# Spectral convolution: each double unit's transposes moved into the double unit that uses them

**Profiler page.** One profiled execution on the slowest core, in us unless ns is written; L12 is line 12 of the kernel. 1 busy time (PEld: TensorE's weight loads), 2 busy tenths in 40 slices (PEclk: granted clock), 3 DMA queues, 4 the chain that ended last, 5 costly groups with the idle time before them and its releaser, 6 DMA issues.

```text
span 2487.0 us, 112483 instructions
## 1 busy us (share of the span) xinstructions
PE 2121.1 (85%) x47589; PEld 1552.8 (62%) x47589; DVE 1505.9 (61%) x2311; ACT 1434.0 (58%) x2501; POOL 575.6 (23%) x525
## 2 busy tenths in 40 slices
PE   5666767677665589999999999999999999999988
PEld 1332323233454277777778777777787787787766
DVE  0000000000277878888888888888888888888844
ACT  2232323233487667766767666676676676777733
POOL 0000000000100533333333333333333333333300
PEclk8998889888888599999999999999999999999989
DMA  9999999999642169999999999999999999999978
GB/s 394 420 420 421 420 420 420 421 420 421 213 97 54 68 233 338 343 329 341 335 331 340 336 331 342 329 346 327 334 341 334 330 345 329 343 340 340 345 276 330
DMA packets 163746, 820.53 MB, mean 330 GB/s; under 512 B 64787, under 2 KB 65293, under 8 KB 65293
## 3 DMA queue, kind: packets, MB, share of 16 engines
q1 hardware_dynamic: 163164, 818.76, 88.0%
q0 software_dynamic: 432, 0.21, 0.1%
HBM read 550.69 MB, written 268.44 MB: 329 GB/s over the span
## 4 chain that ended last, share of the span: by engine, by line
PE 55%; DMA 28%; issue 6%; DVE 6%; ACT 4%; SPq 1%; ACTq 0%; DVEq 0%; POOL 0%; POOLq 0%
DMA ring<-in_x 28%; PE bank L561 16%; PE bank L523 15%; PE bank L551 7%; PE bank L532 6%; PE bank L386 6%; DVE ring L907 2%; PE bank L419 2%; PE bank L402 2%; DVE brest L892 1%; DVE ring L897 1%; ACT ring L229 1%; SPq L249 1%; SPq L304 1%; ACT spec L216 1%
## 5 line engine op out<-in xcount | busy, mean ns | idle before, releaser
L342 POOL COPY copies<-spec 124x504 bf16 (+1 forms) x512 | 563.8, 1101 | 1139.9 <-PE bank L532 987.5
L907 DVE TENSOR_TENSOR ring<-bank,ring 128x512 f32<-128x512 f32 x1024 | 659.7, 686 | 269.3 <-PE bank L561 268.1
L719 ACT COPY xt<-bank 128x512 f32<-128x512 f32 x1024 | 607.8, 594 | 291.3 <-PE bank L523 255.0
L523 PE MATMUL bank<-ident,ring 128*128 128x128 f32 x4096 | 646.3, 280 | 48.9 <-DMA ring<-in_x 33.9
L561 PE MATMUL bank<-w_two,xt 64*64 64x64 f32 x32768 | 597.9, 221 | 5.8 <-issue 5.6
L561 PEld LDWEIGHTS bank<-w_two,xt 64*64 64x64 f32 x32768 | 526.7, 135 | 117.5 <-issue 117.5
L523 PEld LDWEIGHTS bank<-ident,ring 128*128 128x128 f32 x4096 | 473.5, 141 | 142.8 <-issue 55.9
L386 PE MATMUL bank<-ring,dft_h 128*32 128x512 f32 x2048 | 300.2, 721 | 195.7 <-DMA ring<-in_x 162.0
L729 ACT CAST b<-brest 126x512 bf16<-126x512 f32 x512 | 317.0, 619 | 240.0 <-DVE brest L892 240.0
L198 DVE COPY spec<-bank 128x336 f32<-128x336 f32 x64 | 47.7, 745 | 607.6 <-PE bank L402 602.6
L892 DVE SCALAR_TENSOR_TENSOR brest<-b,part,bank 126x512 f32<-126x512 bf16 x512 | 380.3, 743 | 39.5 <-ACT b L724 35.8
(11 more groups left out here) (46 smaller groups left out, 642.7 us busy)
## 6 DMA issues: line engine op xcount, KB each, us to landing
ring<-in_x SPq DMA_DIRECT2D x512, 1024.0 KB, 9.1
out_y<-ring SPq DMA_DIRECT2D x256, 1024.0 KB, 4.8
ring<-in_k_re SPq DMA_DIRECT2D x20, 320.0 KB, 3.8
ring<-in_k_im SPq DMA_DIRECT2D x20, 320.0 KB, 4.7
dft_w<-in_t_w SPq DMA_DIRECT2D x1, 160.0 KB
inv_w<-in_t_iw POOLq DMA_DIRECT2D x1, 124.0 KB, 8.2
ident<-in_t_id SPq DMA_DIRECT2D x1, 64.0 KB
inv_h<-in_t_ih POOLq DMA_DIRECT2D x1, 63.0 KB, 10.6
```

The source lines that it names most:

```text
L342: pool.tensor_copy(dst, src).then_inc(copies_in, 1)
L523: last = pe.transpose(bank[half][:, P * q:P * (q + 1)], ring[:, at:at + P], ident[:])
L719: act.copy(xt[:, d % 2, half * UNIT:(half + 1) * UNIT], bank[half][:]).then_inc(xt_in, 1)
L907: dve.tensor_tensor(x_unit, sub(bank[2 + u % 4][:], 0, [[1, UW], [UW, C]]), x_unit, ALU.add).then_inc(added, 1)
```

**Timings so far.**

| What | Value |
|---|---|
| Time, median of 3 runs | 2479.97 us (2475.45 to 2484.44) |
| Profiled execution: its own time / its span | 2488.79 us / 2487.0 us |
| Mean granted TensorE clock | 0.942 |
| 940 to 2300 us: TensorE busy | 1323.36 of 1360 us, granted clock 1.00 |
| 940 to 2300 us: VectorE / ScalarE busy | 1138.50 / 949.14 us |
| 940 to 2300 us: DMA share | 0.93, 336 to 337 GB/s |
| 2400 to 2487 us: TensorE busy, DMA share | 70.85 of 87 us, 0.84 |

**Task.**

```python
# x: (16, 256, 256, 64) float32, NHWC; kernel: (20, 20, 64, 64) complex; w_lin: (64, 64)
kernel = kernel_real + 1j * kernel_imag
fft = jnp.fft.rfftn(points, axes=(1, 2))
idx1 = jnp.concatenate([jnp.arange(H - M1 // 2, H), jnp.arange(0, M1 // 2)])
modes = fft[:, idx1, :M2, :]
modes = jnp.einsum('xyij,bxyj->bxyi', kernel, modes)
spec = jnp.zeros((B, H, W // 2 + 1, C), dtype=fft.dtype).at[:, idx1, :M2, :].set(modes)
ifft = jnp.fft.irfftn(spec, s=(H, W), axes=(1, 2))
return ifft + points @ w_lin.T + points
```

**Patch.** In `quarter`, a double unit's two transposes now come in the same iteration as its matmuls with w_lin, first, ahead of the matmuls along w; the matmuls along h come after those, with a wait for both copies to `xt` ahead of the second. The prologue's transposes and the special last quarter go. On ScalarE the two copies of a double unit come one after the other, ahead of the two casts, in place of copy, cast, copy, cast.

```diff
--- before.py
+++ after.py
@@ -563,33 +563,27 @@
                                              tile_position=(r * C, e * C))
                 last.then_inc(unit_done, 1)
 
-            def quarter(Q, groups=8, last=False):
+            def quarter(Q, groups=8):
 
                 for s in range(8):
-                    for half in range(2):
-                        if s < 7:
-                            turn_x(Q, s + 1, half)
-                        elif not last:
-                            turn_x(Q + 1, 0, half)
-                        inverse_h(Q, s, half)
-                    if last and s == 7:
-                        pe.wait_ge(xt_in, 2 * (8 * Q + s) + 2)
+                    turn_x(Q, s, 0)
+                    turn_x(Q, s, 1)
                     if s < groups:
                         whole_inverse_w(8 * Q + s + GROUPS + 2, s)
+                    inverse_h(Q, s, 0)
+                    pe.wait_ge(xt_in, 2 * (8 * Q + s) + 2)
+                    inverse_h(Q, s, 1)
                     linear(s)
 
             for n in range(GROUPS + 2):
                 whole_inverse_w(n, n)
-            for half in range(2):
-                turn_x(0, 0, half)
             END = 4 * NB
             quarter(0)
             with pe.Fori(1, END - 5) as Q:
                 quarter(Q)
             quarter(END - 5, groups=6)
-            with pe.Fori(END - 4, END - 1) as Q:
+            with pe.Fori(END - 4, END) as Q:
                 quarter(Q, groups=0)
-            quarter(END - 1, groups=0, last=True)
 
 
         @block.scalar
@@ -728,29 +722,23 @@
                 wait(act, b_in, n - 1)
                 act.copy(b2[:, v % 2, :], brest[:, v % 2, :]).then_inc(b2_in, 1)
 
-            def inverse(b, last):
+            def inverse(b):
                 for d in range(STEPS):
-                    turned = None if last and d + 1 == STEPS else (b, d + 1) if d + 1 < STEPS else (b + 1, 0)
-                    m = d + GROUPS + 1
-                    if turned:
-                        take_x(*turned, 0)
-                    group(first_part, b, m)
-                    if turned:
-                        take_x(*turned, 1)
-                    group(second_part, b, m)
+                    take_x(b, d, 0)
+                    take_x(b, d, 1)
+                    group(first_part, b, d + GROUPS + 1)
+                    group(second_part, b, d + GROUPS + 1)
 
             first_part(0, 0, 0)
             for n in range(GROUPS + 1):
                 if n < GROUPS:
                     group(first_part, 0, n + 1)
                 group(second_part, 0, n)
-            take_x(0, 0, 0)
-            take_x(0, 0, 1)
-            inverse(0, False)
+            inverse(0)
             with act.Fori(1, NB - 3) as b:
-                inverse(b, False)
+                inverse(b)
             for b in range(NB - 3, NB):
-                inverse(b, b == NB - 1)
+                inverse(b)
 
 
         @block.vector
```

**Outcome.** New time over old: 1.0695, so slower.

The kernel after the change takes 2651.58 us (median, 2650.86 to 2654.99), against 2480.02 us before: a ratio of 1.0695 with a 95% interval of 1.0673 to 1.0716, 171.6 us more. The time lies inside the range of the prediction and 51.6 us above its likeliest case.

The account below looks back on a forecast made before the run. TensorE was taken to set the last stage's pace, 3.00 us per double unit, growing to 3.29 us: 139 us over 478 double units, plus 5 us for the last 34, less some 24 us, gives +120 us, 2600 us (range 2540 to 2660).

Parts of the forecast that it names:

- likeliest case: Whole kernel after the change: predicted time of 2600 us, +120 us.
- the copies' timeline: Last stage, ScalarE: first copy starts at 0.62 us, second runs from 1.10 to 1.69 us, just as TensorE arrives at the wait.
- 0.24 us of release: TensorE at the new wait: starts 0.24 us after the awaited copy ends, as VectorE did after a cast.
- 0.05 us of reloading weights: TensorE behind the new wait: some 0.05 us per double unit to reload weights, part of 0.29 us exposed.
- ScalarE would not become the limit: Last stage: ScalarE's second cast ends near 3.8 us, before the next copy is due at 3.9 us.
- the last term: Waits for x: the longer period hides part of the present ones, taking some 24 us off the added time.
- 139 - 24 = 115 us: 478 double units with w matmuls: 478 x 0.29 = 139 us added, less some 24 us of hidden waits for x.
- The last 34 double units: End of the last stage, without w matmuls: cover lost too, but DMA engines already hold them up; 5 us added.
- The way to no slowdown: Release costs TensorE next to nothing, w and h matmuls cover both copies: period 3.00 us, 2480 us; within 0.3%: chance 0.05.

**Why the prediction came out as it did.**

The main cause of the 171.6 us is that TensorE now waits in every double unit for ScalarE's copies of that double unit's own transposes, with only 0.66 us of other matmuls to cover them; before, they had a whole period. With the new order on both engines but the transposes one double unit ahead again, the kernel took 2494.13 us, 14 us above the kernel before. The time follows the cover: with the wait one matmul earlier, which takes 0.22 us off the cover, the most frequent period was 3.52 instead of 3.30 us; with the wait ahead of the fourth w matmul, which adds 0.11 us, it was 3.13 us and the time 2552.16 us; and with the second copy cut to half its columns, which made a pair of copies 0.21 us shorter, 0.21 us went from the period and 94 us from the time.

The prediction said that the copies' timeline, counted from the end of the w_lin matmuls, would end at 1.69 us, just as TensorE arrives at the wait. This held: 1.71 us in the trace.

It put what stays exposed at 0.24 us of release (the time from the end of the awaited instruction to the start of the engine that waits) and 0.05 us of reloading weights, 0.29 us per double unit. The sum nearly held and its parts didn't, so that part of the forecast was lucky: the period grew from 2.99 to 3.30 us most often, of which 0.13 us are the release and 0.17 us what the second matmul along h adds more behind a wait (0.39 instead of 0.22 us), here called its refill. The starts of the matmuls say the same as the chain of waits: the second matmul along h starts 0.54 us after the first, and 0.22 us after it where the transposes are one double unit ahead. The 0.24 us had been read off VectorE's start after a cast, but VectorE was still busy with its instruction before; without that it starts 0.04 us after the cast. No row shows the 0.05 us: the load of that matmul's weights starts 0.01 us ahead of it and has no piece of its own in the chain. Two errors, a release put too high and a refill left out, cancelled. The Trainium skill (TensorE: Matmul & The Clock Gate, section on single matmul latency) has a constant part of about 0.166 us in the latency of a lone matmul at the full clock. The refill of 0.17 us agrees with it.

It said that ScalarE would not become the limit: its second cast would end ahead of the next copy. That held: in the kernel after, that cast ends 0.32 us before the next copy starts. It rests on the new order of copies and casts, for with ScalarE in its old order the kernel took 2869.00 us.

The step that failed is the last term: that the longer period, by hiding the waits for x, would give some 24 us back on balance. The waits for x did go, 33.9 us of them in the whole span, 20 us of these in the double units with w matmuls. But the lead of one double unit had also hidden ScalarE's stop at each turn of its loop over the images, some 3 us long, and that was left out of the sum. From 1200 to 2300 us of the trace before, TensorE's transposes waited nine times for ScalarE, 4.7 us in all; with the wait ahead of the fourth w matmul it waited nine times there too, 24.2 us in all, 2.7 us each, and when the copy was shortened 25.5 us. ScalarE's copies stood still eleven times in the whole span, so this is an estimated 2.2 x 11 = 24 us. In the kernel after, the chain (start us, us added, what) and the timeline of TensorE (start us, duration us) around one such turn; L738 is the loop, L713 the copy, L551 the matmul along h, L523 the transposes:

```profile
1528.29 0.04 ACTq L738
1528.34 3.21 issue
1531.54 0.06 ACTq L738
```

```profile
1533.03 0.39 PE L551 MATMUL bank<-ring,inv_h 126*128 x1 [2.58 <-ACT xt L713]
...
1534.44 1.93 PE L523 MATMUL bank<-ident,ring 128*128 128x128 f32 x8
```

After the stop, in which TensorE idled 2.58 us, the granted clock falls to 0.51, the lower of its two levels, for one double unit: the eight transposes take 1.93 us instead of 1.09. This came behind five of the nine stops from 1200 to 2300 us, and the double unit there took some 4.6 us instead of 3.3. The window (us; busy us and instructions of PE, PEld, DVE, ACT, POOL; granted clock, DMA share, GB/s):

```profile
1534.50:1538.00 3.50, 3.50 (x16) 2.30 (x15) 2.44 (x4) 1.97 (x4) 0.62 (x1) 0.51 0.54 227
```

The release was also 0.1 us longer in 109 of the 478 double units with w matmuls, 11 us in all.

The two traces show how the terms came out. From the w_lin matmuls of the first double unit to those of the 478th it took 1654.8 us after and 1495.9 us before, 159 us more, where 139 - 24 = 115 us were forecast. Some 148 us of it are the steady period (0.31 x 478), 9 more than forecast; the other 11 us stand where 24 were taken off, so that term is 35 us out. The last 34 double units, from their first w_lin matmuls to the end, took 127.4 instead of 111.2 us, 16 us more, where 5 were forecast: without w matmuls only 0.22 us cover the copies there. These shortfalls make 55 us. The 51.6 us by which the forecast was short are less, as the traces differ by 12.2 us the other way ahead of the first w_lin matmuls, while the profiled execution of the kernel before was 8.8 us above its median.

The way to no slowdown that the prediction named, a release that costs TensorE next to nothing, did not come about: 0.13 us and a refill behind it, in nearly every double unit.

**What to carry to other kernels.**

Work that runs one step ahead is a buffer: it hides the steady latency of the other engine, and also that engine's rare long stops, so both belong in the sum when it is taken away. Before a gap between two engines is read as the price of a release, look whether the second engine was still busy; and count what the first matmul behind the wait takes longer (0.17 us here) as well as the wait. More cover bought with more switches between kinds of matmuls can cost all that it saves: splitting the w_lin matmuls into two halves around two w matmuls took ScalarE out of the chain and left the time at 2648.32 us.

**What the runs showed of the hardware.**

ScalarE stops for some 3 us each time its image loop turns (3.21 us in the chain above; from 1200 to 2300 us of the kernel after, nine times and 26.0 us in all). The Trainium skill (Runtime: NRT & Kernel Launch, instruction fetch mechanics) says that a taken branch out of the engine's instruction window has to fetch its target first. The stop stands between two instructions of the loop's line, which agrees, but no run here took the branch away.

VectorE's L897, which finishes a w result, takes 0.74 us, and 1.4 us where GpSimd's copy starts just ahead of it. In the kernel with the new order and the transposes one double unit ahead, the timeline shows both (start us, duration us):

```profile
1203.31 1.08 POOL L342 COPY copies<-spec 124x504 bf16 x1 [2.12 <-PE bank L532]
...
1203.53 1.41 DVE L897 SCALAR_TENSOR_TENSOR ring<-b,part,brest 126x512 bf16<-126x512 bf16 x1
```

There L897's mean is 0.945 us from 1200 to 2300 us, against 0.743 us in the kernel before, and around 1203 us VectorE sets the pace: the double unit takes 3.2 instead of 2.99 us, as 108 of the first 478 do. This is a likely cause of that kernel's 14 us, though not tried by itself. The Trainium skill (SBUF — State Buffer, section on the two separate sides) says that a VectorE operation with two inputs in SBUF and a GpSimd operation that reads SBUF exclude each other on a shared pair of ports. The ends agree: L897 ends 0.55 us after the copy (1204.94 against 1204.39), so that most of its own 0.74 us ran only once the copy had ended, and so it is in 114 of the 115 long ones of that kernel.
